# A mixture's token table: fillers taken off TensorE, and the marked one-hots stored in another order

## What was changed

The 24 filler matmuls ahead of the table's own are left out. The marked one-hots are stored with the 16 columns of a step outermost, so that the 2A elements that one matmul reads as its moving operand lie side by side (they were 16 elements, 32 bytes, apart). ScalarE and VectorE, which write them, now write with a step of 2A elements between neighbours in their loop. The stationary operand `at_lo` keeps its layout.

```diff
-        marked = [one(f"marked{q}", [H2, 2, A, EACH], BF16) for q in range(STEPS)]
+        marked = [one(f"marked{q}", [H2, EACH, 2, A], BF16) for q in range(STEPS)]
...
         def _(pe):
-            fill(pe, k, summed_ps, 24)
             for q in range(STEPS):
                 pe.wait_ge(lows, q + 1)
                 pe.wait_ge(by_row, q + 1)
                 pe.wait_ge(by_tile, q + 1)
                 for j in range(EACH):
-                    last = pe.matmul(summed_ps[:, 0:2 * A], at_lo[q][:, :, j], marked[q][:, :, :, j].rearrange("p a n -> p (a n)"),
+                    last = pe.matmul(summed_ps[:, 0:2 * A], at_lo[q][:, :, j], marked[q][:, j].rearrange("p a n -> p (a n)"),
...
-                nc.scalar.activation(marked[q][:, 0], at_hi[q][:], ACT.Copy, scale=one_more[:, 0:1]).then_inc(by_row, 1)
+                nc.scalar.activation(marked[q][:, :, 0, :].rearrange("p j a -> p a j"), at_hi[q][:], ACT.Copy, scale=one_more[:, 0:1]).then_inc(by_row, 1)
...
-                nc.vector.tensor_tensor(marked[q][:, 1], at_hi[q][:], of_step(own, q, A), ALU.mult).then_inc(by_tile, 1)
+                nc.vector.tensor_tensor(marked[q][:, :, 1, :].rearrange("p j a -> p a j"), at_hi[q][:], of_step(own, q, A), ALU.mult).then_inc(by_tile, 1)
```

## The program it belongs to

```python
h = h + _L0_ffn_ref(_layernorm(h), router_w, Wg, Wu, Wd)     # 8 experts, gated
h = h + _L1_ffn_ref(_layernorm(h), Wr, W1, b1, W2, b2)       # 16 experts, with biases

# _L0_ffn_ref; _L1_ffn_ref differs in the expert itself
logits = xf @ router_w.T
top_logits, top_idx = jax.lax.top_k(logits, 2)
top_w = jax.nn.softmax(top_logits, axis=-1)
for e in range(E):
    w_e = jnp.sum(top_w * (top_idx == e), axis=-1)
    hid = jax.nn.silu(xf @ Wg[e].T) * (xf @ Wu[e].T)
    out = out + hid @ Wd[e].T * w_e[:, None]
```

## Baseline

| what | value |
|---|---|
| median of 3 runs | 2479.34 us (2476.23 to 2482.14) |
| the profiled execution: time, span | 2480.92 us, 2479.1 us |
| TensorE busy, mean granted clock | 2288.5 us (92%), 0.952 of 2.4 GHz |
| fillers ahead of the table (L235), first and second mixture | 180.28 to 187.71 us, 811.26 to 818.92 us |
| table matmuls (L454), first mixture | 64 with 110 columns, 187.55 to 200.91 us |
| table matmuls (L454), second mixture | 64 with 126 columns, 818.76 to 833.94 us |
| table weight loads (L454) | 128, 148 ns each on average |
| granted clock, 184 to 188 / 188 to 194 / 194 to 201 us | 0.98 / 0.75 / 0.50 |

### Profiler output for the unedited kernel

One profiled execution on the slowest core, in us unless ns is written; L12 is line 12 of the kernel. 1 busy time (PEld: TensorE's weight loads), 2 busy tenths in 40 slices (PEclk: granted clock), 3 DMA queues, 4 the chain that ended last, 5 costly groups with the idle time before them and its releaser, 6 DMA issues. The chain is left out here.

```text
span 2479.1 us, 51986 instructions
## 1 busy us (share of the span) xinstructions
PE 2288.5 (92%) x18109; PEld 2016.9 (81%) x18109; DVE 1292.5 (52%) x3758; ACT 876.7 (35%) x2142; POOL 474.0 (19%) x555
## 2 busy tenths in 40 slices
PE   9968999999993899998999899999798999999997
PEld 9957999998882699997888787777567898888986
DVE  2662333335995311113888756666476274562744
ACT  2421222223882233332333324443344242443430
POOL 1201323232431144442222101000021010010100
PEclk9977999999996799999999899999799999999999
DMA  4115646541110686772000000000002724527265
GB/s 117 30 30 129 191 121 171 157 121 46 49 30 13 186 253 209 234 221 63 20 20 6 1 14 8 7 7 10 13 18 77 202 72 125 150 65 204 71 166 157
DMA packets 234352, 234.56 MB, mean 95 GB/s; under 512 B 29672, under 2 KB 214846, under 8 KB 234078
## 3 DMA queue, kind: packets, MB, share of 16 engines
q1 hardware_dynamic: 220638, 203.56, 29.6%
q0 software_dynamic: 11328, 27.08, 3.3%
q10 hardware_dynamic: 2240, 1.99, 0.3%
HBM read 274.56 MB, written 35.25 MB: 125 GB/s over the span
## 5 line engine op out<-in xcount | busy, mean ns | idle before, releaser
L592 PE MATMUL f_pg<-f_vxT,f_w 128*128 128x128 f32 x2076 | 257.0, 279 | 4.4 <-DVE f_vxT L662 3.0
L592 PEld LDWEIGHTS f_pg<-f_vxT,f_w 128*128 128x128 f32 x2076 | 251.2, 195 | 7.2 <-DVE f_vxT L662 4.4
L604 PE MATMUL f_po<-f_wd,f_hid 128*128 128x192 f32 x1416 | 250.0, 326 | 1.2 <-DVE f_vout L688 0.6
L604 PEld LDWEIGHTS f_po<-f_wd,f_hid 128*128 128x128 f32 x1416 | 227.3, 190 | 2.0 <-issue 1.7
L564 POOL DMA_INDIRECT f_answers<-f_vout,f_to_row x118 | 116.5, 987 | 392.1 <-DVE f_vout L686 239.5
L673 DVE TENSOR_TENSOR f_hid<-f_silu,f_pg 128x128 f32<-128x128 f32 x330 | 80.2, 285 | 204.3 <-ACT f_silu L641 190.2
L641 ACT ACTIVATE f_silu<-f_pg 128x128 f32<-128x128 f32 x330 | 76.8, 276 | 291.8 <-PE f_pg L598 271.8
L646 ACT ACTIVATE f_hid<-f_pg,f_b 128x128 f32<-128x128 f32 x378 | 104.4, 374 | 180.2 <-PE f_pg L598 180.2
L598 PE MATMUL f_pg<-f_vxT,f_wr 64*128 64x128 f32 x2076 | 148.9, 285 | 0.0
L2998 DVE TENSOR_TENSOR s_y<-s_bank,s_b 128x384 f32<-128x384 f32 x64 | 35.3, 557 | 201.0 <-PE s_bank L2779 170.3
L2591 POOL TENSOR_TENSOR s_small<-s_small,s_half 128x2 f32<-128x2 f32 x64 | 44.3, 693 | 497.9 <-DVE s_small L2928 497.9
(11 more groups left out here) (416 smaller groups left out, 4735.7 us busy)
## 6 DMA issues: line engine op xcount, KB each, us to landing
f_wd<-in_L_ffn_W SPq DMA_DIRECT2D x63, 576.0 KB
f_wd<-in_L_ffn_WdT SPq DMA_DIRECT2D x55, 576.0 KB
f_w<-in_L_ffn_W SPq DMA_DIRECT2D x63, 384.0 KB
f_w<-in_L_ffn_WgT SPq DMA_DIRECT2D x55, 384.0 KB
f_w<-in_L_ffn_WuT SPq DMA_DIRECT2D x55, 384.0 KB
s_w<-in_w SPq DMA_DIRECT2D x64, 288.0 KB, 3.7
s_w<-in_w SPq DMA_DIRECT2D x64, 192.0 KB, 4.3
s_y<-s_y SPq DMA_DIRECT2D x128, 96.0 KB
```

Source lines behind the costliest of these rows:

```text
L592: pe.matmul(pg[j][:, a * ROWS:(a + 1) * ROWS], lift[a][r][:, j * 128:j * 128 + 128], xT[r][:, 0, :], start=(a == 0), stop=False, skip_grou ...
L604: last = pe.matmul(po[:, 0:D], hid[r][:, j, :], wd[r][:, j, :], start=(at == 0), stop=(at == FC - 1))
```

## Forecast, written ahead of the run

The path was taken to run through both token tables, with VectorE setting the pace after the change; about 6 us from the first gather and 1 to 3 from the second make about 8 off 2479.3: 2471.5 us, range 2465 to 2476.5.

## Measured

About level: a run takes 0.35% more time than it did.

| | before | after |
|---|---|---|
| median | 2478.13 us (20 runs, 2471.08 to 2486.97) | 2487.88 us (20 runs, 2479.52 to 2498.46) |
| ratio, 95% interval | | 1.0035 [1.0020, 1.0049], that is +8.7 us [5.0, 12.1]; the two medians lie 9.75 us apart |
| profiled execution: time, span | 2480.92 us, 2479.1 us | 2490.34 us, 2488.5 us |
| VectorE's marked write, first / second table | 0.61 / 0.68 us | 4.16 / 4.50 us |
| ScalarE's marked write, first / second table | 1.03 / 1.14 us | 4.27 / 4.65 us |

The account below looks back on a forecast made before the run.

Parts of the forecast that it names:

- the price of the strided output: VectorE's marked write in each of four steps: losing its fast rate adds an estimated 0.5 us per step.
- The other side: Both tables: scattered two-byte writes fivefold slower, gathers waiting for weights, tables some 2 us later, 2484 us; slower had chance 0.04.
- The gathers' part of that case: Gathers after the tables: issued earlier, they wait until the weights have drained; part of the 2484 us case.
- What was said of TensorE's pace: Table matmuls: 0.21 us each at 110 columns, 0.24 at 126, following the columns, not the clock; price of the strided moving operand.
- these last 16: TensorE's last 16 matmuls of the first table: bounded by the 148 ns weight load, 2.4 us, ending at 194.7 instead of 200.9.
- The start of the table: First table: matmuls start as the fillers end, although VectorE had the first step's operands ready over four microseconds earlier.
- the whole gain: First mixture: table ends 6 us earlier; the gather, issued at 197.3, lands near 205, worth about 6 us.

## Afterwards

### Why the prediction was wrong

The main cause: the new layout makes VectorE and ScalarE write two-byte elements 220 or 252 bytes apart, and each such write takes 4.1 to 4.7 us instead of 0.6 to 1.1. There are four steps per token table and two tables, one in each mixture of experts; VectorE stands in the path in every step. From VectorE's first conversion to the experts' first matmul the two tables together take 65.0 instead of 58.4 us (the mean of three traces each), 6.6 us more. All else averages 2424.0 us before and 2422.9 after in the same traces. The measured loss is 8.7 us [5.0, 12.1].

- **The step that failed is the price of the strided output.** The prediction put it at 0.5 us more per step for VectorE, as if only the fast rate were lost, and nothing for ScalarE. It measured 3.55 us more per step in the first table (0.61 to 4.16) and 3.8 in the second (0.68 to 4.50); ScalarE's went from 1.03 to 4.27 us. VectorE's last write of `at_lo`, the stationary operand that TensorE waits for, was forecast to end at 192.3 us and ended at 203.4. Counted from the first conversion that is 13.8 us later than before; TensorE, which then needed 1.7 instead of 10.6 us more, gave 8.9 of them back, so the table's sum was read 4.9 us later. With the same layout but the loops turned, so that the writes run along neighbours, the marking took 1.72 us and the kernel 2477.6 us against 2479.75, no measurable difference; with the strided layout and the fillers put back it lost 0.44% [0.25, 0.62]. So the writes are the cause, and the missing fillers are not.
- The Trainium skill, "Vector Engine (DVE) Microarchitecture Reference", section "Measured stream behaviour on trn2", has a single output stepping 24 four-byte words every element at 2.50 to 2.51 ns per column. By it 880 elements would be an estimated 2.2 us. For two-byte elements 220 bytes apart the trace has 4.16, so the page points the right way and the measurement is nearly twice as much.
- **The other side was named, with too small a chance.** The prediction's strongest counter-case was scattered writes fivefold slower and a time of 2484 us. VectorE's became 6.8 times slower and ScalarE's 4.1 times. The gathers' part of that case, that they wait until the weights have drained, did not happen: coming later, the first one met nearly idle DMA engines (share 0.04 instead of 1.08) and landed in 3.0 us instead of 7.4, which took 4.4 us off the loss in the first mixture. Slower had been given 0.04.
- **What was said of TensorE's pace held, one price of it did not.** It was set by the strided moving operand and not by the clock: 64 matmuls took 13.4 us with or without fillers ahead, and with neighbours side by side 16 take 1.69 us at the 1.2 GHz level. The prediction had these last 16 at 2.4 us, bounded by weight loads of 148 ns; 16 weight loads took 1.48 us there, 92 ns each. The Trainium skill, "SBUF — State Buffer", section "Specifications (TRN2)", says that full bandwidth needs two or more hits per 16-byte line; the operand stepped 32 bytes, and its 1.9 ns per column agrees.
- **The start of the table held, its worth did not.** With the fillers alone left out TensorE started 4.2 us earlier in the stretch and the sum was read 4.1 us earlier. The first transposition gained 2.2 us in each mixture, where the prediction let the first mixture keep the whole gain. There the experts do not begin when the table is ready: with the loops turned VectorE was done and waited 4.48 us, until ScalarE's queue had issued the next layer's loads, and the gather, issued only 0.2 us earlier than before, then met the weights' stream (DMA share 1.07 to 1.10, landed in 6.0 us). That the loads are the limit is read from the 0.5 us between their last issue and the end of the wait; it was not tried.
- **The first pair of profiles would have told another story.** 9.4 us lay between their spans, and 9.5 us between their tails, the stretch from the third layer's start to the end, behind all that was changed; the tables' 6.3 us were hidden by 6.4 us that other stretches gave back. A second and third profile of each kernel gave tails of 1330.5, 1331.6 and 1343.8 us before and 1340.0, 1343.6 and 1327.9 after. Late tables made by 46 fillers instead of 24, with the old layout, cost 0.32% [0.03, 0.61], about what the change costs, 0.35% [0.20, 0.49].

Left open: leaving out the fillers alone shortened the tables by 4 us and the whole by nothing that can be measured (ratio 1.0007 [0.9994, 1.0019]); the rest of that trace, 2426.6 us, lies inside the range of the kernel before (2420.3 to 2431.3), so one trace cannot say where the 4 us went. The runs' spans and mean granted clocks, less the tables as traced, give an estimate: without the fillers the rest averages 2424.9 us at a clock of 0.957 (12 runs), in the kernel before 2419.3 us at 0.959 (28 runs), with standard errors of 1.0 and 0.7 us. By it the gain was lost outside the tables, at a lower clock. This isn't tied to the missing fillers alone, as with the new layout and the fillers in place the rest is 2425.4 us at 0.958 (11 runs, 1.8 us), and with the loops turned and no fillers 2421.4 us at 0.960 (12 runs, 1.8 us). Nor do the runs say what decides whether the clock falls at the start of the third layer.

### What to carry to other kernels

A layout that makes one engine's read contiguous can make another's write scattered: price both sides from a measured access with that step before moving it, and turn the producer's loop so that the writes, not the reads, run along neighbours. A stage that is ready earlier is worth only what the next gate lets through, so look for every queue that must drain before the next stage begins. In a program whose untouched parts vary by more than 10 us, compare the stretch that was changed over several traces before explaining a difference of the whole.

### What the runs showed of the hardware that was not expected

- A two-byte write with a step of 220 bytes costs 4.7 ns per element on VectorE (4.16 us for 880) and 4.85 ns on ScalarE (4.27 us). Each pays it alone: 4.07 and 4.21 us with the other not marking.
- Reading with a step of 32 bytes costs less and about alike on three engines: 2.0 ns per element on VectorE (1.72 us for 880), 2.1 on ScalarE (1.88 us), 1.9 ns per column on TensorE (13.4 us for 64 times 110).
- The same unchanged third layer ran its first 40 us at a mean granted clock of 1.00 in some executions and 0.83 in others, and the stretch from there to the end took from 1327.9 to 1343.8 us.
